# Dense graph attention in chunks: two of each unit's five leaky-ReLU bends move from VectorE to GpSimd

## The chip, the cores and the metric

The kernel runs on one core of a Trainium2 chip. The core has TensorE (PE), VectorE (DVE), ScalarE (ACT), GpSimd (POOL) and SyncE (SP), which issues most of the DMAs. The metric is the device time of one execution in microseconds, as the median of several runs. The profile is of one execution of its own.

## The reference, cut to what matters

Two graph layers with 3125 nodes, 128 features and 103125 edges, each followed by a residual and a layer norm. The change touches the second layer, an attention over the edges:

```python
h_att = features @ Watt_w + Watt_b
a1, a2 = (a[:d], a[d:])
e = leaky_relu(h_att[src] @ a1 + h_att[dst] @ a2, 0.2)
e = e - max(e)
exp_e = exp(e)
denom = segment_sum(exp_e, dst)
alpha = exp_e / (denom[dst] + 1e-09)
h_msg = features @ W1_w + W1_b
h_neigh = segment_sum(h_msg[src] * alpha, dst)
sum_h = features + h_neigh
prod_h = features * h_neigh
out = leaky_relu(sum_h + prod_h @ W2_w + W2_b, 0.2)
x = layernorm(x + out)
```

With s1 the score of a source node and s2 that of a destination, the weight of a pair is exp(leaky_relu(s1 + s2) - max).

## The kernel before

The kernel is written engine by engine: each stage is a block with one instruction list per engine, and semaphores order the lists. The stages follow one another: `prep` (constants, node products), `rank` (places of the edges, lines 435 to 631), `conv` (the first layer over edges, with POOL issuing indirect DMAs), `ranges` and `count` (a dense table of how many edges join each pair of nodes), `nodes` (end of the first layer), `peak` (the maximum of the scores) and `last` (the attention and the end, from line 1757).

In `last` the attention is computed densely over all pairs of nodes. The 3125 nodes are 25 tiles. Destinations stand in five chunks c of five tiles of 126, sources in five groups h of five tiles of 128. A unit is one pair (c, h), 25 in all, in the order of c and within it of h; n counts them. A unit's weights are a tile `wgt` of 128 rows (a source each) by 5 (destination tile) by 5 (source tile k) by 126. There are three such buffers. For each unit:

- DVE "bends" (`bend`, L1887): for each k, the larger of 0.2 s2 - 0.8 s1 and s2, over 128 x 630. `s2_slope` holds 0.2 s2 (L1894), `s1_back` is -0.8 s1, one number per row. The s1 left out of the maximum enters in the exponential. A bend waits until the matmuls of the unit that had the buffer before, n-3, are done (`a_used`).
- ACT takes the exponentials (L1833), five of 128 x 630, with a bias per row. It waits for `z_done`, which the last of the unit's bends raises.
- DVE takes the smaller of the weight and 1 and multiplies by the table of counts `c_in` (L1903), 128 x 3150 in one instruction; SP loads `c_in` into three buffers.
- PE does 25 matmuls (L1952) of the weights with the messages and a column of ones, summed over h in `ps_wh`.

DVE's order is written out: `bend(n+1)` stands ahead of unit n's product. The end of chunk c-1 is put between the units of chunk c. After the product of h=1 comes `average` (L1849 to L1856: denominators, reciprocal, five scalings out of PSUM), after that of h=2 `mix` (L1864, L1866), after that of h=3 `finish_rows` (L1873 to L1539: the outer leaky ReLU, residual, statistics). PE transposes (`turn`) behind h=1 and computes the output products (`output`, L1941 to L1943) behind h=2; ACT's `slope` (L1827) stands behind the exponentials of h=2 and so ahead of those of h=3. After the last chunk come its own average, mix, finish and the normalisation of all rows.

POOL has no work in `last`. In `rank` it makes constants with fills and selections (L482 to L499) while DVE prepares the window masks (L511 to L516).

Of the kernel before, what the change touches and what calls it, by code (L numbers as in the profile page):

```python
# [10 lines left out]
ALU = mybir.AluOpType  # L11
# [3 lines left out]
P = 128  # L15
# [6 lines left out]
Q = 126  # L22
QN = NB * Q
CQ = CB * Q
# [24 lines left out]
HG = 5  # L49
# [16 lines left out]
SLOPE = 0.2  # L66
# [3 lines left out]
def build(nc, a, out):  # L70
    ctx = ExitStack()
    with ctx:
# [3 lines left out]
        def sem(name):  # L76
            return ctx.enter_context(nc.semaphore(name))
# [4 lines left out]
        def dram(name, shape, dt=F32):  # L82
            return nc.dram_tensor(name, shape, dt).ap()
# [4 lines left out]
        h_rows = h_table.rearrange("n (k d) -> (n k) d", d=D)  # L88
        dst16 = dram("dst16", [EP], I16)
        cf_parts = dram("cf_parts", [3, TQ * D], BF16)  # L90

        passed = sem("passed")

# [111 lines left out]
        with ExitStack() as prep:  # L205
            def tmp(name, shape, dt=F32):
                return prep.enter_context(nc.sbuf_tensor(name, shape, dt))
# [32 lines left out]
            block = prep.enter_context(nc.Block())  # L240
# [191 lines left out]

        with ExitStack() as rank:
            def tmp(name, shape, dt=F32):
                return rank.enter_context(nc.sbuf_tensor(name, shape, dt))
# [24 lines left out]
            over = tmp("over", [1, RMAX])  # L462
            extra_r = tmp("extra_r", [1, 1])

            made = sem("r_made")
            rk = sem("rk")
            rank_mm = sem("rank_mm")
            own_mm = sem("own_mm")
            own_done = sem("own_done")
            own_sum = sem("own_sum")  # L470

            def span_of(b):
                return b * P, min(P, NT - b * P)
# [4 lines left out]
            block = rank.enter_context(nc.Block())  # L478
# [109 lines left out]
            def _(pe):  # L588
# [31 lines left out]
                for b in range(TB):  # L620
                    t0, n = span_of(b)
                    for k in range(OB):
# [7 lines left out]
                                                  first_2[:, t0:t0 + n], start=False, stop=True, skip_group_check=True)  # L630
                        mm.then_inc(own_mm, 1)

        with ExitStack() as conv:
# [109 lines left out]
            block = conv.enter_context(nc.Block())  # L746
# [366 lines left out]
        s2_b = loan[:, 0:QN]  # L1113
# [3 lines left out]
        s1_back = sb("s1_back", [P, NB])  # L1117
# [19 lines left out]
        with ExitStack() as ranges:  # L1137
# [35 lines left out]
            made = sem("made")  # L1173
# [4 lines left out]
            block = ranges.enter_context(nc.Block())  # L1178
# [125 lines left out]
        with ExitStack() as count:  # L1304
# [101 lines left out]
            block = count.enter_context(nc.Block())  # L1406
# [350 lines left out]
        with ExitStack() as last:  # L1757
# [2 lines left out]

            c_in = tmp("c_in", [P, 3, CB, HG, Q])
            s2_slope = tmp("s2_slope", [P, QN])
            wgt = tmp("wgt", [P, 3, CB, HG, Q])
            denom = tmp("denom", [Q, CB])
            inv = tmp("inv", [Q, CB])
# [9 lines left out]
            c_here = sems("c_here", 3)  # L1775
            sloped_s2 = sem("sloped_s2")
            z_done = sem("z_done")
            e_done = sem("e_done")
            w_done = sem("w_done")
            a_used = sem("a_used")  # L1780
# [20 lines left out]
                return ps_wh[0:Q, c % 2, b // 3, b % 3 * MR:b % 3 * MR + n]  # L1801

            block = last.enter_context(nc.Block())

            @block.sync
            def _(sp):
# [15 lines left out]
            @block.scalar  # L1822
            def _(act):
                def slope(c):
                    act.wait_ge(y_mm, c + 1)
                    need(act, steep_done, c)
                    nc.scalar.activation(sloped[:, :, :], ps_d_flat[0:Q, 0:CB * P].rearrange("p (b d) -> p b d", d=D),  # L1827
                                         ACT.Copy, scale=SLOPE).then_inc(slope_done, 1)

                for n, (c, h) in enumerate(UNITS):  # L1830
                    act.wait_ge(z_done, n + 1)
                    for k in range(HG):
                        e = nc.scalar.activation(wgt[:, n % 3, :, k, :], wgt[:, n % 3, :, k, :], ACT.Exp,  # L1833
                                                 bias=s1_less[:, h * HG + k:h * HG + k + 1])
                    e.then_inc(e_done, 1)
                    if c and h == 2:
                        slope(c - 1)
                slope(NC - 1)
                act.wait_ge(var_done, NC)
                nc.scalar.activation(ln_std[0:Q, :], ln_var[0:Q, :], ACT.Sqrt).then_inc(std_done, 1)  # L1840

            @block.vector
            def _(dve):
                def average(c):

                    dve.wait_ge(a_used, (c + 1) * HB)
                    for k, n in ((0, 3), (1, 2)):
                        dens = ps_wh[0:Q, c % 2, k, 0:n * MR].rearrange("p (b m) -> p b m", m=MR)[:, :, D]
                        ins = nc.vector.tensor_scalar(denom[:, k * 3:k * 3 + n], dens, 1e-9, None, ALU.add)  # L1849
                    ins.then_inc(den_done, 1)  # L1850
                    dve.wait_ge(den_done, c + 1)
                    nc.vector.reciprocal(inv[:], denom[:]).then_inc(inv_done, 1)
                    dve.wait_ge(inv_done, c + 1)
                    need(dve, nt_mm, c)
                    for b in range(CB):
                        ins = nc.vector.tensor_scalar(neigh[:, b, :], num(c, b, D), inv[:, b:b + 1], None, ALU.mult)  # L1856
                    ins.then_inc(neigh_done, 1)

                def mix(c):

                    dve.wait_ge(nt_mm, c + 1)
                    need(dve, y_mm, c)
                    x = x1_t[:, c * CQ:(c + 1) * CQ].rearrange("p (b n) -> p b n", n=Q)
                    nc.vector.tensor_tensor(prod[:].rearrange("p (b n) -> p b n", n=Q), slots(ps_v_flat, P, Q), x,  # L1864
                                            ALU.mult)
                    nc.vector.tensor_tensor(total[:].rearrange("p (b n) -> p b n", n=Q), slots(ps_v_flat, P, Q), x,  # L1866
                                            ALU.add).then_inc(mix_done, 1)

                def finish_rows(c):

                    dve.wait_ge(slope_done, c + 1)
                    need(dve, y_done, c)
                    nc.vector.tensor_tensor(steep[:, :, :], ps_d_flat[0:Q, 0:CB * P].rearrange("p (b d) -> p b d", d=D),  # L1873
                                            sloped[:, :, :], ALU.max).then_inc(steep_done, 1)
                    dve.wait_ge(steep_done, c + 1)
                    nc.vector.tensor_tensor(y[:, c * CB:(c + 1) * CB, :], steep[:, :, :],  # L1876
                                            x1[0:Q, c * CB:(c + 1) * CB, :], ALU.add).then_inc(y_done, 1)
                    dve.wait_ge(y_done, c + 1)
                    stats(dve, y, st, mv, c, stat_done, aggr_done).then_inc(var_done, 1)

                def bend(n):

                    c, h = UNITS[n]
                    if n >= 3:
                        dve.wait_ge(a_used, n - 2)
                    for k in range(HG):
                        ins = nc.vector.scalar_tensor_tensor(  # L1887
                            wgt[:, n % 3, :, k, :],
                            s2_slope[:, c * CQ:(c + 1) * CQ].rearrange("p (t n) -> p t n", n=Q),
                            s1_back[:, h * HG + k:h * HG + k + 1],  # L1890
                            s2_b[:, c * CQ:(c + 1) * CQ].rearrange("p (t n) -> p t n", n=Q), ALU.add, ALU.max)
                    ins.then_inc(z_done, 1)

                nc.vector.tensor_scalar(s2_slope[:], s2_b, SLOPE, None, ALU.mult).then_inc(sloped_s2, 1)  # L1894
                dve.wait_ge(sloped_s2, 1)
                bend(0)
                for n, (c, h) in enumerate(UNITS):
                    if n + 1 < len(UNITS):
                        bend(n + 1)
                    dve.wait_ge(c_here[n % 3], (n // 3 + 1) * 16)  # L1900
                    dve.wait_ge(e_done, n + 1)
                    w = wgt[:, n % 3, :, :, :].rearrange("p t h n -> p (t h n)")
                    nc.vector.scalar_tensor_tensor(w, w, 1.0, c_in[:, n % 3, :, :, :].rearrange("p t h n -> p (t h n)"),  # L1903
                                                   ALU.min, ALU.mult).then_inc(w_done, 1)
                    if c and h == 1:
                        average(c - 1)
                    if c and h == 2:
                        mix(c - 1)
                    if c and h == 3:
                        finish_rows(c - 1)  # L1910
                average(NC - 1)
                mix(NC - 1)
                finish_rows(NC - 1)
                dve.wait_ge(std_done, 1)
                nc.vector.reciprocal(ln_rstd[0:Q, :], ln_std[0:Q, :]).then_inc(rstd_done, 1)
                dve.wait_ge(rstd_done, 1)
                for c in range(NC):
                    for b in range(CB):
                        k = c * CB + b
                        ins = nc.vector.tensor_scalar(y[:, k, :], y[:, k, :], ln_mean[0:Q, k:k + 1],  # L1920
                                                      ln_rstd[0:Q, k:k + 1], ALU.subtract, ALU.mult)
                    ins.then_inc(norm_done, 1)
# [75 lines left out]
```

## Time and profile before

| | us |
|---|---|
| median of 3 runs | 2275.48 (2273.65 to 2278.62) |
| the profiled execution | 2280.65 |
| its span, first to last instruction | 2278.9 |
| PE busy in the span | 1457.8 |
| DVE busy | 1405.5 |
| ACT busy | 805.0 |
| POOL busy | 813.8 |
| `last`, from 1982.0 to the end of the span | 296.9 |

The busy times are sums over all the stages, which differ in what they use. Engine names in the rows: PEld is TensorE's weight load; DVE, ACT, POOL, SP as above, with a q for an engine's queue. A line such as L1887 is a line of the kernel before. A 32-bit float matmul shows as two records, so a unit's 25 matmuls are x50.

### The profile page before, as it was taken

To read this page: it belongs to the slowest core of one execution; us is meant where nothing else is said; L and a number is where in the kernel's file an instruction comes from. 1 tells how busy PE (TensorE), PEld (TensorE's weight loads), DVE (VectorE), ACT (ScalarE), POOL (GpSimd) and SP (SyncE) were. 2 spreads that over 40 slices of the span, in tenths; PEclk is the share of its full clock that TensorE was granted. 3 is DMA by queue.
4 is the path that set the end of the run, shared out by engine and by line. 5 is a ranking of instruction groups with operands and counts; after the bars stand their busy time and mean duration, and the time that the engine had idled before them with its cause. 6 is when DMAs were issued, how large, how long until landed. Compare 5 with 4: busy or idle time off the path is not lost. (4 is left out here: it accounts for less than half of the span.)

```text
span 2278.9 us, 33599 instructions
## 1 busy us (share of the span) xinstructions
PE 1457.8 (64%) x9052; PEld 1115.9 (49%) x9052; DVE 1405.5 (62%) x3127; ACT 805.0 (35%) x1341; POOL 813.8 (36%) x838
## 2 busy tenths in 40 slices
PE   6275666667776877767873655566665681087774
PEld 4133333446564666645663554354443450087764
DVE  1696444456664766656663334499994318998774
ACT  1004444444444444545451000077773100143331
POOL 0203777777777777777776000000000000000000
PEclk9999878889888988889886886688886555598886
DMA  3102233255553655546552542033343000164431
GB/s 122 44 1 73 85 90 91 85 154 150 151 151 109 173 149 148 154 123 157 149 153 84 131 123 72 0 143 164 149 171 114 0 1 0 73 212 163 150 114 29
DMA packets 216535, 250.84 MB, mean 110 GB/s; under 512 B 32755, under 2 KB 168083, under 8 KB 213112
## 3 DMA queue, kind: packets, MB, share of 16 engines
q1 hardware_dynamic: 188960, 194.98, 30.1%
q0 software_dynamic: 25856, 53.42, 6.8%
q10 hardware_dynamic: 1624, 1.24, 0.2%
q8 instruction: 53, 0.87, 0.2%
q14 instruction: 42, 0.34, 0.0%
HBM read 149.02 MB, written 100.53 MB: 110 GB/s over the span
## 5 line engine op out<-in xcount | busy, mean ns | idle before, releaser
L1093 POOL DMA_INDIRECT edge_rows<-x_rows,pos_now x808 | 797.6, 987 | 350.6 <-issue 201.9
L869 PEld LDWEIGHTS ps_d<-back_one,back 128*128 128x128 f32 x1380 | 195.0, 215 | 269.9 <-DVE back_one L981 189.6
L869 PE MATMUL ps_d<-back_one,back 128*128 128x128 f32 x1380 | 209.2, 306 | 180.7 <-DVE agg_t L999 134.6
L928 ACT ACTIVATE h_edge<-ps_wh 128x512 f32<-128x512 f32 x202 | 120.4, 596 | 453.6 <-PE ps_wh L860 452.2
L966 DVE COPY pos_now<-pos 128x4 int32 (+1 forms) x202 | 36.3, 180 | 389.9 <-DMA edge_rows<-x_rows,pos_now 389.9
L860 PE MATMUL ps_wh<-wf,filt 128*128 128x128 f32 x1616 | 268.3, 318 | 5.8 <-DVE filt L960 4.9
L860 PEld LDWEIGHTS ps_wh<-wf,filt 128*128 128x128 f32 x1616 | 235.3, 224 | 14.4 <-DVE filt L960 12.9
L836 PE MATMUL ps_v<-f_t,wf 128*128 128x512 f32 x404 | 230.0, 654 | 14.7 <-DMA f_t<-in_f_t 14.7
L971 DVE SCALAR_TENSOR_TENSOR x_rows<-ps_wh,w_col,h_edge 128x128 f32<-128x128 f32 x808 | 226.7, 342 | 5.0 <-ACT h_edge L928 4.9
L1952 PE MATMUL ps_wh<-loan,wgt 128*126 128x129 f32 x1250 | 164.8, 299 | 76.2 <-DVE wgt L1903 76.1
L1952 PEld LDWEIGHTS ps_wh<-loan,wgt 128*126 128x126 f32 x1250 | 160.9, 212 | 80.0 <-DVE wgt L1903 79.9
L896 PE MATMUL ps_d<-tail_one,back 128*128 128x128 f32 x570 | 95.8, 346 | 89.3 <-DVE tail_one L1035 89.1
L1392 DVE TENSOR_TENSOR oh_key<-key,iota_key 128x1350 bf16<-128x1350 bf16 x175 | 148.9, 851 | 0.0
L918 ACT ACTIVATE sp_abs<-ps_v 128x512 f32<-128x512 f32 x202 | 120.6, 597 | 73.2 <-PE ps_v L836 72.6
L849 PE MATMUL ps_wh<-cf,ones 128*128 128x512 bf16 x202 | 89.7, 444 | 83.1 <-DVE x_rows L971 83.1
L960 DVE SCALAR_TENSOR_TENSOR filt<-ps_v,sp_log 128x512 f32<-128x512 f32 x202 | 137.7, 682 | 4.0 <-ACT sp_log L923 3.9
L896 PEld LDWEIGHTS ps_d<-tail_one,back 128*128 128x128 f32 x570 | 92.1, 257 | 92.9 <-DVE tail_one L1035 92.9
L1387 DVE TENSOR_TENSOR oh_lo<-lo,iota_lo 128x1152 bf16<-128x1152 bf16 x175 | 130.7, 747 | 0.0
L923 ACT ACTIVATE sp_log<-sp_exp 128x512 f32<-128x512 f32 x202 | 127.3, 630 | 6.4
L920 ACT ACTIVATE sp_exp<-sp_abs 128x512 f32<-128x512 f32 x202 | 127.2, 630 | 6.5
L1587 POOL MEMSET room<- 128x50 f32 x1 | 0.1, 140 | 332.4 <-POOLq L1304 332.4
L1833 ACT ACTIVATE wgt<-wgt,s_less 128x630 f32<-128x630 f32 x125 | 91.6, 813 | 72.9 <-DVE wgt L1887 72.9
(317 smaller groups left out, 2153.3 us busy)
## 6 DMA issues: line engine op xcount, KB each, us to landing
back<-edge_rows SPq DMA_DIRECT2D x75, 645.0 KB
c_tab<-room SPq DMA_DIRECT2D x25, 1575.0 KB, 5.2
c_in<-c_tab SPq DMA_DIRECT2D x25, 1575.0 KB, 6.6
dst_bc<-dst SPq DMA_DIRECT2D x101, 252.0 KB
back<-edge_rows SPq DMA_DIRECT2D x25, 580.5 KB
edge_rows<-x_rows,pos_now POOLq DMA_INDIRECT x808
f_t<-in_f_t SPq DMA_DIRECT2D x101, 80.0 KB
h_win<-h_table SPq DMA_DIRECT2D x101, 31.5 KB
```

The costliest lines, as they stand in the source:

```text
L836: nc.tensor.matmul(ps_v[:, j, :], wf1[:], f_t[:, u, j * HALF:(j + 1) * HALF], start=True, stop=True).then_inc(v_done[j], 1)
L860: mm = nc.tensor.matmul(ps_wh[:, j, 0, q * D:(q + 1) * D], filt[:, j, q * P:(q + 1) * P], wf2[:], start=False, stop=True, skip_group_check ...
L869: mm = nc.tensor.matmul(acc, back[:, u, k, 0:D], back_one[:, k, :], start=k == k0, stop=k == k1 - 1)
L896: mm = nc.tensor.matmul(ps_d[:, n % 2, 0:P], back[:, n % 2, k, 0:D], tail_one[:, n % 2, k, :], start=k == 0, stop=k == KS[s] - 1)
L920: nc.scalar.activation(sp_exp[:], sp_abs[:], ACT.Exp, scale=-1.0).then_inc(exp_done, 1)
L923: nc.scalar.activation(sp_log[:, j, :], sp_exp[:], ACT.Ln, bias=1.0).then_inc(log_done[j], 1)
L960: nc.vector.scalar_tensor_tensor(filt[:, j, :], ps_v[:, j, :], 0.0, sp_log[:, j, :], ALU.max, ALU.add).then_inc(filt_done[j], 1)
L971: ins = nc.vector.scalar_tensor_tensor(x_rows[:, u, j, q, 0:D], ps_wh[:, j, 0, q * D:(q + 1) * D], w_col[:, bass.ds(t + q, 1)], h_edge[:, ...
L1093: pool.indirect_dma_start(table[s], bass.IndirectOffsetOnAxis(pos_now[:, u, j, q:q + 1], 0), x_rows[:, u, j, q, :], None).then_inc(added[u ...
L1387: nc.vector.tensor_tensor(oh_lo[:, buf, :, :].rearrange("p g (n u) -> p g n u", u=2), lo2[:, at, :].unsqueeze(2).to_broadcast([P, GP, P // ...
L1392: return nc.vector.tensor_tensor(oh_key[:, buf, :, :].rearrange("p g (n u) -> p g n u", u=2), key2[:, at, :].unsqueeze(2).to_broadcast([P, ...
L1952: mm = nc.tensor.matmul(num(c, b, D + 1), wgt[:, n % 3, b, k, :], msg_sb[:, h * HG + k, 0:D + 1], start=h == 0 and k == 0 and b % 3 == 0, ...
```

## The change

POOL gets an instruction list in `last`. For k = 0 and 1 of each unit it makes the bend in two steps: the maximum of 0.8 s2 (a new tile `s2_rest`, made once by DVE) with `s1_back`, and then the sum with `s2_slope`. DVE makes k = 2, 3, 4 as before. ACT takes k = 2, 3, 4 first, and waits for POOL's `z_pool` ahead of k = 0. POOL waits for the same `a_used` as DVE, and for its own maximum (`z_part`) ahead of the sum.

The new list needs two more semaphores. Six of `rank` are therefore allocated singly, cleared and freed at the end of `rank`, with a barrier of all engines behind it.

```diff
+        def stage_sems(held_here, name, n=1):
+            for k in range(n):
+                held_here.append(nc.alloc_semaphore(name=f"{name}{k}"))
+            return held_here[-n:] if n > 1 else held_here[-1]
+
+        def clear_stage(held_here):
+            nc.clear_and_free_semaphores(held_here)
+            nc.all_engine_barrier()
...
-            made = sem("r_made")
+            made = stage_sems(rank_sems, "r_made")
...
+        clear_stage(rank_sems)
...
+            s2_rest = tmp("s2_rest", [P, QN])
...
+            @block.gpsimd
+            def _(pool):
+                pool.wait_ge(sloped_s2, 2)
+                for n, (c, h) in enumerate(UNITS):
+                    if n >= 3:
+                        pool.wait_ge(a_used, n - 2)
+                    s2 = slice(c * CQ, (c + 1) * CQ)
+                    for k in range(2):
+                        nc.gpsimd.tensor_scalar(wgt[:, n % 3, :, k, :],
+                                                s2_rest[:, s2].rearrange("p (t n) -> p t n", n=Q),
+                                                s1_back[:, h * HG + k:h * HG + k + 1], None, ALU.max).then_inc(z_part, 1)
+                    for k in range(2):
+                        pool.wait_ge(z_part, n * 2 + k + 1)
+                        ins = nc.gpsimd.tensor_tensor(wgt[:, n % 3, :, k, :], wgt[:, n % 3, :, k, :],
+                                                      s2_slope[:, s2].rearrange("p (t n) -> p t n", n=Q), ALU.add)
+                    ins.then_inc(z_pool, 1)
...
                     act.wait_ge(z_done, n + 1)
-                    for k in range(HG):
+                    for k in (2, 3, 4, 0, 1):
+                        if k == 0:
+                            act.wait_ge(z_pool, n + 1)
...
                         dve.wait_ge(a_used, n - 2)
-                    for k in range(HG):
+                    for k in range(2, HG):
...
                 nc.vector.tensor_scalar(s2_slope[:], s2_b, SLOPE, None, ALU.mult).then_inc(sloped_s2, 1)
+                nc.vector.tensor_scalar(s2_rest[:], s2_b, 1.0 - SLOPE, None, ALU.mult).then_inc(sloped_s2, 1)
                 dve.wait_ge(sloped_s2, 1)
                 bend(0)
```

## Rows read from the trace of the kernel before

**Rows 1.** Stretches: from:to, us; busy PE, PEld, DVE, ACT, POOL; clock, DMA, GB/s

```profile
2026.20:2033.50 7.30, 5.77 (x50) 5.58 (x50) 7.30 (x7) 3.70 (x6) 0.00 (x0) 1.00 0.65 223
...
2079.20:2083.00 3.80, 3.71 (x19) 3.71 (x20) 3.80 (x6) 0.40 (x1) 0.00 (x0) 0.57 0.70 208
```

**Rows 2.** The chain of waits that ended last: start us, us, what

```profile
1991.70 3.45 DVE wgt L1903
1995.19 8.72 PE ps_wh L1952 x50
...
2040.75 0.15 DVE denom L1849 x2
...
2042.53 3.93 DVE wgt L1887 x5
2046.46 3.36 DVE wgt L1903
...
2065.07 3.44 DVE wgt L1903
2068.51 0.74 DVE steep L1873
...
2071.96 3.92 DVE wgt L1887 x5
...
2079.29 7.45 PE ps_wh L1952 x50
...
2099.83 3.36 DVE wgt L1903
2103.24 7.44 PE ps_wh L1952 x50
...
2115.74 0.70 ACT sloped L1827
2116.45 3.56 ACT wgt L1833 x5
```

**Rows 3.** Instructions in order of time: start, us, what [idle before <-releaser]

```profile
1982.00 1.80 DVE L1894 TENSOR_SCALAR s_slope<-loan 128x3150 f32<-128x3150 f32 x1 [0.30 <-PEq L1688]
...
2003.93 4.02 DVE L1887 SCALAR_TENSOR_TENSOR wgt<-s_slope,s_back,loan 128x630 f32<-128x630 f32 x5 [1.52 <-PE ps_wh L1952]
...
2033.53 5.77 PE L1952 MATMUL ps_wh<-loan,wgt 128*126 128x129 f32 x50 [1.51 <-DVE wgt L1903]
```

**Rows 4.** Who waited for whom, 1982 to 2247: us, times, longest

```profile
DVE wgt L1903 <- ACT wgt L1833: 44.4, 4, 11.6
```

**Rows 5.** Groups of POOL instructions: busy us, mean ns | idle before

```profile
L493 POOL TENSOR_SCALAR_AFFINE_SELECT sel_w<-sel_w 57x3200 bf16<-57x3200 bf16 x1 | 3.0, 3023 | 0.0
...
L1189 POOL TENSOR_SCALAR_AFFINE_SELECT anti<-anti 128x128 f32<-128x128 f32 x1 | 0.3, 294 | 0.1
```

**Rows 6.** The rank stage, DVE and POOL in order of time

```profile
81.33 0.59 DVE L511 TENSOR_SCALAR lo_i<-src_col 128x808 int32<-128x808 int32 x1 [11.05 <-PEq L205]
...
81.52 3.16 POOL L484 MEMSET sel_w<- 57x3200 bf16 x1
81.84 4.39 DVE L512 TENSOR_SCALAR hi_i<-src_col 128x808 int32<-128x808 int32 x1
...
85.04 0.77 POOL L487 MEMSET first<- 57x808 bf16 x1
...
86.77 3.60 DVE L514 CAST hi_bf<-hi_i 128x808 bf16<-128x808 int32 x1
86.92 3.02 POOL L493 TENSOR_SCALAR_AFFINE_SELECT sel_w<-sel_w 57x3200 bf16<-57x3200 bf16 x1
```

**Rows 7.** Line 516 alone: durations min/median/max ns

```profile
L516 DVE TENSOR_SCALAR win<-hi_bf x25: 352/362/3079, 90.4 to 99.8; 128x808 bf16<-128x808 bf16 x25
```

**Rows 8.** Groups of DVE instructions over the whole span

```profile
L981 DVE TENSOR_TENSOR back_one<-back_lo,iota_f 128x640 f32<-128x640 f32 x138 | 113.4, 822 | 2.4
...
L1876 DVE TENSOR_TENSOR y<-steep,room 126x640 f32<-126x640 f32 x5 | 4.1, 825 | 0.2
```

More of the change, by code:

```diff
@@ L430, in _ @@
                         left = cf_left
+        rank_sems = []
         with ExitStack() as rank:
@@ L463, in build @@
             extra_r = tmp("extra_r", [1, 1])
-            made = sem("r_made")
[L466 to L470, printed above, removed]
+            made = stage_sems(rank_sems, "r_made")
+            rk = stage_sems(rank_sems, "rk")
+            rank_mm = stage_sems(rank_sems, "rank_mm")
+            own_mm = stage_sems(rank_sems, "own_mm")
+            own_done = stage_sems(rank_sems, "own_done")
+            own_sum = stage_sems(rank_sems, "own_sum")
             def span_of(b):
@@ L1777, in build @@
             z_done = sem("z_done")
+            z_part = sem("z_part")
+            z_pool = sem("z_pool")
             e_done = sem("e_done")
```

## The prediction

> **What bounds the kernel now.** I read the table of stretches first, then the chain of waits, the order of instructions where the chain points, and the list of waits. Unit n below is the n-th of the 25 pairs (c, h) of the dense attention; w(n) is its product L1903, m(n) its 25 matmuls.
>
> In the stretch of the first chunk the table shows DVE busy for all of 7.30 us, PE for 5.77, ACT for 3.70 and the DMA engines for 0.65 of their time [rows 1]: DVE bounds a unit. The chain says with what: five bends 3.93, one product 3.36 [rows 2], together 7.29. m(n) takes 5.77 at the full clock [rows 3], so PE waits for DVE.
>
> The list of waits shows the other half: DVE waits 44.4 us in four pieces for ACT [rows 4], once in each of the chunks 1 to 4, ahead of the h=3 product. The chain shows why [rows 2]: after w(12) (ends 2103.2) PE does m(12), 7.44, then the previous chunk's output up to 2115.7, ACT the slope, 0.70, and only then the five exponentials, 3.56; w(13) follows at 2120.1, 16.9 us after w(12). Nothing that DVE saves counts there. Between such waits, from w(8) at 2065.1 to the end of w(12) at 2103.2, DVE is busy for all of 38.1 us: five products 17.0, four bend groups 15.7, finish_rows 3.4 (2068.5 to 2072.0), average 1.8 (2040.75 to 2042.53) [rows 2].
>
> So a faster bend is worth something in chunk 0 and in three stretches of four bend groups each. After the last wait no bend is left.
>
> **The change part by part.**
>
> *Removed from DVE:* two of five bends. 3.93/5 = 0.786 each [rows 2], so 1.57 per unit; a bend group becomes 2.36, a unit's DVE work 5.72.
>
> *Added to DVE:* s2_rest, the shape of the 1.80 us scaling [rows 3]. Unit 0 would hide it if POOL's part arrives no sooner, see below.
>
> *The rank stage:* its semaphores are freed, with a barrier. A stage boundary costs 0.30 in front of the scaling [rows 3]. The clearing has no row: I take 1.0 in all, bounds 0.3 and 3.
>
> *ACT* makes the same five exponentials, the two of POOL last. Nothing is added; it has 3.6 us of slack per unit [rows 1].
>
> *POOL's work, P per unit.* Its instructions that read and write SBUF are selections: 294 ns at 128 elements, 3023 at 3200 [rows 5]; the line through them is 0.18 + 0.888 ns per element, 0.74 for 630. I take 0.74 for a maximum. The sum has two inputs; no row has one on POOL. Low bound: as one input, 0.74, P = 3.0. If the inputs come one after the other: 0.18 + 2x0.56 = 1.30, P = 2x0.74 + 2x1.30 = 4.1, which I take. High bound: the per-row number also costs a stream and each of two waits on z_part 0.25 (an estimate from the 0.30 of a stage boundary [rows 3]): 5.7. The Trainium skill (GPSIMD Engine Reference, Elementwise — side-by-side cycle accounting) gives 4497 ns for such a sum over 2048 elements; an estimate from it is 1.38 for 630 and P = 4.2, which would add 1 to 2 us to the sum. No run here shows it yet.
>
> P alone is below DVE's 5.72 and PE's 5.77. The question is whether POOL works beside DVE. In the rank stage they did not [rows 6]: hi_i (L512) has the shape of lo_i (L511), which took 0.59, and took 4.39. It was waiting from 81.84 through four POOL fills in a row, and ended at 86.23, 0.42 after the last of them (85.04 + 0.77). hi_bf (L514) took 3.60 while POOL's 3.02 us selection ran, although it had been issued before it. The first of the 25 win instructions took 3079 ns, the median 362 [rows 7]. One instruction excludes the other to its end, and POOL's next goes ahead of a waiting DVE instruction unless POOL itself waits for something.
>
> Those DVE instructions have one SBUF input. The bends and the product have two, and no row shows one beside a POOL instruction that reads SBUF. Against: DVE's L981, two inputs of 640 elements, averages 822 ns beside POOL's DMA issues, as L1876 does with POOL idle, 825 [rows 8]; but those issues need not read SBUF. I take exclusion.
>
> The Trainium skill speaks against this change (SBUF — State Buffer, Who interferes with whom): a DVE instruction with two SBUF inputs and a GpSimd instruction that reads SBUF keep each other out for a whole instruction. Every bend, every product and all four POOL instructions of a unit are of those kinds. By it POOL's 4.1 us are added to DVE's 5.72; without it the sum would be that of rival 1.
>
> *Chunk 0 with exclusion.* Scaling and s2_rest end at 1985.7. DVE starts one bend; at 1986.5 POOL takes over. Units 0 to 2 wait for no matmul, and nothing inside a unit makes POOL pause (z_part of its first maximum is up while the second runs). So it goes on for 3x4.1 = 12.3, to 1998.8, as the four fills did. DVE's other two bends end at 2000.4, ACT's five exponentials at 2004.1, w(0) starts at 2004.2 instead of 1991.7 [rows 2]: +12.5. If POOL and DVE took turns, w(0) would start about 1996: +4.3. I take 12.5.
>
> From bend(3), which waits for m(0) (8.72 at the low clock [rows 2]), to w(7) the kernel before needs 2003.93 to 2046.4 = 42.5 [rows 2, 3]. Now: six bend groups 14.2, five products 16.8, and POOL's units 3 to 8, 6x4.1 = 24.6, less the 1.8 of average that POOL may use (its tensor is in PSUM), plus average 1.8: 55.6, +13. With five POOL units ahead of w(7) it is +9. I take 13. Chunk 0: +25; bounds +13 (turns, +9) and, at P = 5.7, +40.
>
> *Three later stretches.* In the 16.9 us wait POOL has room for three units, and three buffers allow no more: behind w(13) it has made 13 to 15. Unit 16 needs m(13), 17 needs m(14), 18 needs m(15). All three fall between w(13) and w(17), where DVE has 31.8 left (38.1 - 6.3). Average hides 1.8. 31.8 + 12.3 - 1.8 = 42.3, +4.2. With two POOL units it is +0.1, with four (unit 19 slips in before w(17)) +8.3. I take 4.2, three times: +13.
>
> *Clock and PE.* m(n) then waits about 4 us per unit. After PE's wait for w(9), ahead of 2079.29, the granted clock was 0.57 for 3.8 us [rows 1], most of it at the 1.2 GHz level, and m(9) took 7.45 [rows 2]; that fits in a unit of 9.9. The output follows m(12) at once, as now. I count nothing; if the first long wait becomes like the others, it adds 1.7.
>
> *Sum.* 25 + 13 + 1 = +39. The profiled execution took 2280.65 (span 2278.9 and 1.75 around it), so 2319.7 on its scale; it lies 5.2 above the median of the runs, 2275.48. Forecast: 2275.48 + 39 = 2314.5, say 2315.
>
> **Rivals.**
>
> *1. POOL and DVE work side by side (faster).* Place: the read of two inputs; it decides if L1887 keeps its 0.79 us pace while POOL runs. For: the L981 row, and P = 4.1 under 5.72. w(0) starts at 1985.8 + 4.1 + two exponentials 1.4 = 1991.4, as before: s2_rest is hidden. Then PE bounds: 5.8 to 7.5 per unit, w(7) at about 2038.9 (-7.5). The later stretches shrink by 6.3 less a wait of 0.8 for PE: -5.5 each. -7.5 - 16.5 + 1 = -23: 2252. The DMA share would be 0.65x7.3/5.8 = 0.82, still below 1.
>
> *2. Exclusion is partial.* If only half of POOL's time excludes DVE (2.05 of 4.1), the start loses 6, the rest of chunk 0 gains 9.4 by its six bend groups and loses 12.3 less 1.8, and a stretch comes to -6.3 + 6.1 - 0.9 = -1: 6 + 1 - 3 + 1 = +5, 2280 within 5. Nothing in the rows is excluded by halves.
>
> *3. No exclusion, but POOL is far slower than its selections.* w(7) needs eight POOL units: 1985.8 + 8P + 1.4, at P = 10 2067, +21. In a later stretch POOL starts unit 16 with the end of m(13), 3.4 + 7.5 = 11 us in, has 17 at 31 and lets w(17) start at 33 instead of 34.7: -2 each. 21 - 6 + 1 = +16, 2291; it decides from P about 9. Against: no POOL instruction of the rows is slower than 1 ns per element.
>
> **Chances.** Exclusion 0.73 (mean +39; own range +18 to +70, so 2293 to 2345, from the low and high P and the two ways to take turns); rival 1 0.18; rival 2 0.06; rival 3 0.03. A change under 0.2% (4.6 us) is what a measurement here can't tell from none. Slower 0.73 + 0.03 less a little: 0.75; faster 0.18 and a part of rival 2: 0.19; same 0.06. To leave out no more than 2 in 10 the range takes most of exclusion, rival 2, rival 3 and the weaker half of rival 1: 2262 to 2342.
>
> **What the profile after would show.** Exclusion: L1887's mean above 0.87 with single ones of several us in front of which POOL was at work, and some of L1903 over 3.43; w(0) about 12 us late and, ahead of it, one long POOL run; a DVE that shows busy nearly throughout chunk 0. Rival 1: L1887 and L1903 unchanged, PE at 5.8 per unit. P by the start-to-start distances of POOL's instructions. The 16.9 us waits stay about as they are in every case. The sum is wrong if POOL lets DVE in between its instructions, or does its units in the waits rather than between them.

## The result: slower by 1.4%

| | before | after |
|---|---|---|
| median of the runs, us | 2279.31 (8 runs, 2273.65 to 2285.62) | 2309.84 (8 runs, 2304.53 to 2318.35) |
| span of the profiled execution | 2278.9 | 2308.8 |
| first instruction of `last` | 1982.00 | 1983.37 |

The ratio is 1.0137, with a 95% interval of 1.0116 to 1.0158: 31 us, where 39 were forecast. The lines of `last` have moved: the bend is L1921, the product L1938, the exponential L1867, POOL's maximum L1828 and its sum L1833, the matmuls L1987.

The starts of the products w(n) cut the 29.9 us of the two spans into parts (before: rows of L1903, after: rows of L1938):

| stretch | before | after | difference |
|---|---|---|---|
| up to the start of `last` | 1982.00 | 1983.37 | +1.4 |
| start of `last` to w(0) | 9.70 | 13.51 | +3.8 |
| w(0) to w(7), chunk 0 | 54.68 | 73.03 | +18.35 |
| w(7) to w(8), first long wait | 18.69 | 20.35 | +1.7 |
| w(8) to w(12) | 34.68 | 37.03 | +2.35 |
| w(13) to w(17) | 34.68 | 36.80 | +2.1 |
| w(18) to w(22) | 34.49 | 36.75 | +2.3 |
| the other three long waits, together | 60.92 | 59.40 | -1.5 |
| w(23) to the end | 49.06 | 48.56 | -0.5 |

The chain of waits of the kernel after (start us, us, what) answers to [rows 2]:

```profile
1986.98 5.21 POOL wgt L1828 x2
1992.19 3.01 POOL wgt L1833 x2
1995.21 6.84 POOL wgt L1828 x2
2002.05 3.59 POOL wgt L1833 x2
2005.64 6.85 POOL wgt L1828 x2
2012.48 3.59 POOL wgt L1833 x2
...
2054.24 3.60 POOL wgt L1833 x2
2057.87 1.55 ACT wgt L1867 x2
```

In chunk 0 nothing but POOL stands on it: two maxima 6.84, two sums 3.6, 10.44 us a unit without a gap. Before, DVE's 7.3 set a unit [rows 1]. One unit of it in order of time (start, us, what, in brackets the idle time before and its releaser):

```profile
2016.06 6.86 POOL L1828 TENSOR_SCALAR wgt<-s_rest,s_back 128x630 f32<-128x630 f32 x2
2016.11 3.68 ACT L1867 ACTIVATE wgt<-wgt,s_less 128x630 f32<-128x630 f32 x5 [6.75 <-POOL wgt L1833]
2017.76 3.44 DVE L1938 SCALAR_TENSOR_TENSOR wgt<-wgt,c_in 128x3150 f32<-128x3150 f32 x1 [2.84 <-ACT wgt L1867]
2021.12 4.24 DVE L1921 SCALAR_TENSOR_TENSOR wgt<-s_slope,s_back,loan 128x630 f32<-128x630 f32 x3
...
2022.89 3.63 POOL L1833 TENSOR_TENSOR wgt<-wgt,s_slope 128x630 f32<-128x630 f32 x2
```

DVE, which bounded this stretch, now waits 2.84 us in the unit, for ACT, and ACT 6.75 for POOL. DVE's three bends take 4.24 where three alone take some 2.4. Single instructions of POOL show what they contain (the second maximum of unit 1 beside the first; the brackets are empty since POOL is never idle):

```profile
1995.19 1.85 POOL L1828 TENSOR_SCALAR wgt<-s_rest,s_back 128x630 f32<-128x630 f32 x1
1997.02 5.03 POOL L1828 TENSOR_SCALAR wgt<-s_rest,s_back 128x630 f32<-128x630 f32 x1
1996.88 3.44 DVE L1938 SCALAR_TENSOR_TENSOR wgt<-wgt,c_in 128x3150 f32<-128x3150 f32 x1 [4.31 <-ACT wgt L1867]
```

The first ran while DVE was idle, 1.85. The second began 0.14 after DVE's product and took 5.03, that is 1.85 and 3.2, nearly the whole product. The product was not lengthened. The groups and the list of waits, from 1983 on:

```profile
L1828 POOL TENSOR_SCALAR wgt<-s_rest,s_back 128x630 f32<-128x630 f32 x50 | 159.1, 3191 | 263.5 <-DVE s_rest L1929 246.1 <-PE ps_wh L1987 17.4
L1921 DVE SCALAR_TENSOR_TENSOR wgt<-s_slope,s_back,loan 128x630 f32<-128x630 f32 x75 | 100.3, 1391 | 2.7 <-PE ps_wh L1987 2.7
L1833 POOL TENSOR_TENSOR wgt<-wgt,s_slope 128x630 f32<-128x630 f32 x50 | 93.4, 1887 | 0.0
```

```profile
ACT wgt L1867 <- POOL wgt L1833: 89.2, 14, 6.8
DVE wgt L1938 <- ACT wgt L1867: 68.7, 14, 10.8
```

DVE's 75 bends are busy for 100.3 us; the 125 of before were busy for 100.2. The bends that the change takes from DVE come back as longer bends; the experiments show that sharing makes them longer. DVE's wait for ACT grew from 44.4 in four pieces [rows 4] to 68.7 in fourteen.

The rank boundary: in the kernel before, L585 starts at 183.69 and the next stage's first fill at 185.94; after:

```profile
184.62 0.58 DVE L596 CAST pos<-pos_f 128x808 int32<-128x808 f32 x1
...
187.29 1.76 DVE L1033 MEMSET f_t<- 128x2048 f32 x1 [2.09 <-issue]
```

2.25 became 2.67: clearing and barrier cost 0.42. The other 0.93 was there ahead of it, before the boundary is reached.

The very start, where POOL was forecast to run on through three units:

```profile
1986.80 1.65 DVE L1921 SCALAR_TENSOR_TENSOR wgt<-s_slope,s_back,loan 128x630 f32<-128x630 f32 x2
1986.98 3.12 POOL L1828 TENSOR_SCALAR wgt<-s_rest,s_back 128x630 f32<-128x630 f32 x1 [246.07 <-DVE s_rest L1929]
1988.37 1.32 DVE L1921 SCALAR_TENSOR_TENSOR wgt<-s_slope,s_back,loan 128x630 f32<-128x630 f32 x1
```

POOL's first maximum took 3.12 where it takes 1.85 alone, and three bends were done within it, the third held up by half a microsecond.

### The profile page after: what moved, and what is told of

The parts are those of the page before. It is cut to its first block and busy times, and to the rows that moved or that the text cites. A ratio compares the mean times of both kernels' runs of the same rounds, so it can differ in the third digit from the quotient of the medians.

```text
span 2308.8 us, 33663 instructions
## 1 busy us (share of the span) xinstructions
PE 1464.6 (63%) x9052; PEld 1119.5 (48%) x9052; DVE 1408.9 (61%) x3078; ACT 805.2 (35%) x1341; POOL 1064.8 (46%) x938
## 5 line engine op out<-in xcount | busy, mean ns | idle before, releaser
L1828 POOL TENSOR_SCALAR wgt<-s_rest,s_back 128x630 f32<-128x630 f32 x50 | 159.1, 3191 | 263.5 <-DVE s_rest L1929 246.1
L872 PE MATMUL ps_wh<-wf,filt 128*128 128x128 f32 x1616 | 263.0, 313 | 5.5 <-DVE filt L972 4.6
L1987 PE MATMUL ps_wh<-loan,wgt 128*126 128x129 f32 x1250 | 177.0, 313 | 93.6 <-DVE wgt L1938 93.6
L1987 PEld LDWEIGHTS ps_wh<-loan,wgt 128*126 128x126 f32 x1250 | 172.8, 225 | 97.7 <-DVE wgt L1938 97.7
L1867 ACT ACTIVATE wgt<-wgt,s_less 128x630 f32<-128x630 f32 x125 | 92.0, 812 | 121.1 <-POOL wgt L1833 89.2
```

The source lines that it names most:

```text
L872: mm = nc.tensor.matmul(ps_wh[:, j, 0, q * D:(q + 1) * D], filt[:, j, q * P:(q + 1) * P], wf2[:], start=False, stop=True, skip_group_check ...
L1828: nc.gpsimd.tensor_scalar(wgt[:, n % 3, :, k, :], s2_rest[:, s2].rearrange("p (t n) -> p t n", n=Q), s1_back[:, h * HG + k:h * HG + k + 1] ...
L1987: mm = nc.tensor.matmul(num(c, b, D + 1), wgt[:, n % 3, b, k, :], msg_sb[:, h * HG + k, 0:D + 1], start=h == 0 and k == 0 and b % 3 == 0, ...
```

## The experiments

Theory A: a DVE instruction with two SBUF inputs and a POOL instruction hold each other up. Theory B: they do not, and POOL is simply slow. All ratios are to the kernel before, run on the same chip. The cuts of the code leave out some lines, marked by dots.

**psum_product.** DVE's product takes its second input from PSUM.

```diff
+            def flat_ps(n):
+                return ps_wh[:, 1 - n // HB % 2, 1, 260:386].unsqueeze(1)
...
-                    nc.vector.scalar_tensor_tensor(w, w, 1.0, c_in[:, n % 3, :, :, :].rearrange("p t h n -> p (t h n)"),
+                    nc.vector.scalar_tensor_tensor(w, w, 1.0, flat_ps(max(n - 1, 0)).to_broadcast([P, CB * HG, Q]),
...
```

> The changed kernel, but DVE's product takes its second input from PSUM (a constant zero) instead of the counts in SBUF; it leaves the counts out of the computation, though they are still loaded. Theory A (a DVE instruction with two SBUF inputs and a POOL instruction keep each other out): the product no longer holds POOL up, so POOL's unit falls from 10.44 us to its own 6.3 plus one to three bends, 7.1 to 8.7; chunk 0 from the product of unit 0 to that of unit 7 falls from 73 to 50 to 61 us, the time to 2280 to 2300. Theory B (POOL's instructions are merely slow, 10.4 us a unit of their own): nothing changes, 2305 to 2315.

Measured: 2262.91, ratio 0.9927 (0.9911 to 0.9944). The unit in chunk 0 is 7.25 us (products at 2011.90, 2019.15, 2026.40). POOL's unit is in theory A's range; the time is below it, since the three later stretches shrink to 31.1, 29.5 and 31.3 us, which the expectation had not counted. Theory B is out. The groups:

```profile
L1832 POOL TENSOR_SCALAR wgt<-s_rest,s_back 128x630 f32<-128x630 f32 x50 | 105.7, 2125 | 285.4 <-DVE s_rest L1934 246.5 <-PE ps_wh L1992 38.9
...
L1925 DVE SCALAR_TENSOR_TENSOR wgt<-s_slope,s_back,loan 128x630 f32<-128x630 f32 x75 | 84.9, 1185 | 0.9 <-PE ps_wh L1992 0.9
```

The maximum falls from 3191 to 2125 ns. The bends, which still have two SBUF inputs, fall from 1391 only to 1185, where 868 is their time alone.

**psum_both.** The bends too.

```diff
...
-                            s2_b[:, c * CQ:(c + 1) * CQ].rearrange("p (t n) -> p t n", n=Q), ALU.add, ALU.max)
+                            flat_ps(max(n - 2, 0)).to_broadcast([P, CB, Q]), ALU.add, ALU.max)
...
```

> As psum_product, and the bends of DVE too take their second input from PSUM, so that no DVE instruction of a unit has two SBUF inputs; the counts and the upper branch of the bend are left out of the computation. Theory A: POOL's unit is its own 6.3 us, L1921 goes back to 0.8 us a piece, PE or POOL bound a unit, and the time is 2250 to 2265, below the kernel before. Theory B: 2305 to 2315.

Measured: 2250.92, ratio 0.9886 (0.9869 to 0.9902), near the forecast of rival 1 (2252). What bounds a unit in chunk 0 is POOL, though, where rival 1 had PE. The groups:

```profile
L1832 POOL TENSOR_SCALAR wgt<-s_rest,s_back 128x630 f32<-128x630 f32 x50 | 92.3, 1858 | 290.1 <-DVE s_rest L1934 246.2 <-PE ps_wh L1992 43.9
...
L1837 POOL TENSOR_TENSOR wgt<-wgt,s_slope 128x630 f32<-128x630 f32 x50 | 69.6, 1415 | 0.0
L1925 DVE SCALAR_TENSOR_TENSOR wgt<-s_slope,s_back,ps_wh 128x630 f32<-128x630 f32 x75 | 60.6, 864 | 1.8 <-PE ps_wh L1992 1.8
```

The bend is back at 864 ns, and POOL's own times can be read, in pairs:

```profile
2019.21 3.69 POOL L1832 TENSOR_SCALAR wgt<-s_rest,s_back 128x630 f32<-128x630 f32 x2
...
2022.87 2.78 POOL L1837 TENSOR_TENSOR wgt<-wgt,s_slope 128x630 f32<-128x630 f32 x2
...
2025.64 3.68 POOL L1832 TENSOR_SCALAR wgt<-s_rest,s_back 128x630 f32<-128x630 f32 x2
```

From maximum to maximum 6.43 us: a maximum 1.84, a sum 1.39. That is P by itself. Beside a DVE with two SBUF inputs it was 10.44.

**psum_before.** The control: the same two edits in the kernel before.

> The control: the kernel before, with the same PSUM inputs for product and bends (the same parts of the computation left out), no POOL work. Both theories: within 0.3% of the kernel before, 2272 to 2286; if it differs, the other two are to be read against it.

Measured: 2278.97, ratio 1.0000 (0.9987 to 1.0013). The PSUM input by itself, and what it leaves out, changes nothing that these runs resolve, so the two runs above stand.

**side_pool.** The reverse: nobody depends on POOL, and only the sharing is left.

```diff
-                    for k in (2, 3, 4, 0, 1):
-                        if k == 0:
-                            act.wait_ge(z_pool, n + 1)
+                    for k in range(HG):
...
-                    for k in range(2, HG):
+                    for k in range(HG):
...
-                        nc.gpsimd.tensor_scalar(wgt[:, n % 3, :, k, :],
+                        nc.gpsimd.tensor_scalar(spare[:, :, k, :],
...
```

> DVE makes all five bends as before; POOL makes the same four instructions per unit into a spare tile that nobody reads or waits for (s2_slope in the place of s2_rest). What POOL costs here it costs by sharing alone. Theory A: DVE is held up by 3 to 6 us per unit, L1921's mean goes from 0.87 to 1.2 or more, L1938's over 3.5, 2310 to 2380. Theory B: the time of the kernel before, 2272 to 2286, and DVE's instructions unchanged.

Measured: 2335.74, ratio 1.0242 (1.0217 to 1.0267). The groups of 1982 to 2250, and four instructions in a row:

```profile
L1920 DVE SCALAR_TENSOR_TENSOR wgt<-s_slope,s_back,loan 128x630 f32<-128x630 f32 x112 | 133.3, 1253 | 0.0
...
L1936 DVE SCALAR_TENSOR_TENSOR wgt<-wgt,c_in 128x3150 f32<-128x3150 f32 x21 | 81.1, 3860 | 32.0 <-ACT wgt L1866 32.0
```

```profile
2021.47 3.43 DVE L1936 SCALAR_TENSOR_TENSOR wgt<-wgt,c_in 128x3150 f32<-128x3150 f32 x1
2021.92 4.27 POOL L1833 TENSOR_TENSOR spare<-spare,s_slope 128x630 f32<-128x630 f32 x1
2024.82 2.04 DVE L1920 SCALAR_TENSOR_TENSOR wgt<-s_slope,s_back,loan 128x630 f32<-128x630 f32 x1
2026.15 1.96 POOL L1833 TENSOR_TENSOR spare<-spare,s_slope 128x630 f32<-128x630 f32 x1
```

The sum (1.39 alone) waits for the rest of the product and takes 4.27; the next bend (0.87) waits for the sum and takes 2.04. The unit is 10.66 us (products at 2010.81, 2021.47, 2032.13): DVE's 7.28 lost 3.4, POOL's 6.43 lost 4.2. It is not all one after the other, which would be 13.7: 3.0 us overlap. So the exclusion is partial: of POOL's 6.43 us DVE loses about half. The product holds POOL up for nearly its whole length; bends and POOL's instructions overlap in part. Why they do was not tested.

**side_fill.** What kind of POOL instruction excludes? The kernel is the one before, with the change's freed semaphores and barrier, and POOL only fills.

```diff
+                    ins = nc.gpsimd.memset(spare[:, :], 1.0)
+                    ins.then_inc(z_pool, 1)
...
```

> As side_pool, but in the place of the four instructions POOL makes one fill of 6300 bf16 elements per unit, about 6.2 us, into the spare tile: it writes SBUF and reads nothing. Theory A1 (what excludes is the read of SBUF by POOL against the second input of DVE, as the skill has it): no cost, 2272 to 2286, L1921's kind at 0.87. Theory A2 (any POOL instruction that works on SBUF excludes DVE, as the fills of the rank stage did): like side_pool or worse, 2320 to 2400. Theory B, no exclusion, fell already.

Measured: 2280.22, ratio 1.0014 (0.9999 to 1.0029): no change clear of noise. So the boundary of the rank stage, which this kernel has too, is not where the 31 us come from.

```profile
L1826 POOL MEMSET spare<- 128x6300 bf16 x25 | 133.7, 5347 | 341.1 <-DVE s_slope L1919 244.7 <-PE ps_wh L1977 96.3
...
L1912 DVE SCALAR_TENSOR_TENSOR wgt<-s_slope,s_back,loan 128x630 f32<-128x630 f32 x125 | 100.2, 869 | 1.2 <-PE ps_wh L1977 1.1
```

5.35 us of fills per unit leave the bend at 869 ns. A POOL instruction that only writes does not disturb these. The Trainium skill (SBUF — State Buffer, Who interferes with whom) makes this distinction, and the run agrees.

**pool_one.** One bend of five on POOL.

```diff
-                    for k in range(2):
+                    for k in range(1):
...
-                    for k in range(2, HG):
+                    for k in range(1, HG):
```

> The changed kernel with one bend of five on POOL and four on DVE. By exclusion with the measured POOL times (1.84 for a maximum, 1.39 for a sum, 3.2 a unit): DVE's own 3.15 + 3.36 and some 2 us of waits, 8 to 9 us per unit in chunk 0 instead of 7.3, the later stretches even: 2280 to 2295, slower than before, faster than the change. If POOL as the last in each unit's chain were the matter and not the sharing, POOL at 3.2 would hide: 2265 to 2272.

Measured: 2288.9, ratio 1.0049 (1.0022 to 1.0077), inside the range expected by exclusion. In the profiled execution, the quickest of the five (2277.58), w(0) to w(7) take 58.3 us, against 54.7 and 73.0.

```profile
L1921 DVE SCALAR_TENSOR_TENSOR wgt<-s_slope,s_back,loan 128x630 f32<-128x630 f32 x100 | 113.1, 1190 | 0.1
```

One bend fewer per unit, and DVE's bends are busy for 113.1 us in place of 100.2. Here POOL does wait (108.4 us for PE) and is not the bound: it is DVE that is held up. One bend moved costs 0.5%; two cost 1.4%.

**slope_late** and **slope_late_after.** The chain of before pointed to the long waits, so ACT's `slope` and DVE's `finish_rows` go behind h=4, in the kernel before and in the changed one.

```diff
-                    if c and h == 2:
+                    if c and h == 4:
                         slope(c - 1)
...
-                    if c and h == 3:
+                    if c and h == 4:
                         finish_rows(c - 1)
```

> The kernel before, without the change, with ACT's slope of the chunk before put behind the exponentials of h=4 instead of h=2, and finish_rows behind the product of h=4 instead of h=3. The 10 us waits of DVE in the chunks 1 to 4 go, DVE has 43 us of work per chunk where it took 55: 2230 to 2245. If another wait takes their place, over 2260.

> The changed kernel with the same move of slope and finish_rows. The waits in which POOL worked unhindered are gone; POOL's unit of 10.4 us sets every unit, 5x10.4 = 52 us per chunk: 2285 to 2300, so that the price of the change grows from 1.4% to some 2.5% of slope_late. If POOL's work were limited by the waits' chain rather than by sharing, it would gain as much as slope_late: 2260 to 2270.

Measured: without POOL 2230.8, ratio 0.9794 (0.9767 to 0.9820); with POOL 2290.88, ratio 1.0060 (1.0041 to 1.0079). The first beats both kernels: DVE's product waits 0.5 us for ACT in place of 44.4.

```profile
L1903 DVE SCALAR_TENSOR_TENSOR wgt<-wgt,c_in 128x3150 f32<-128x3150 f32 x25 | 85.8, 3432 | 0.5 <-ACT wgt L1833 0.5
```

In the second ACT waits for POOL in every unit:

```profile
ACT wgt L1867 <- POOL wgt L1833: 152.8, 25, 6.8
```

The unit is 10.4 to 10.6 us in most places, in the later chunks too. Without the long waits POOL has hardly any undisturbed time, and the price of the change grows from 31 us to 60.

A version in which ACT makes some of the bends, and one with a faster form of POOL's maximum, were not tried.

## Why the prediction was right, and where it was not

**That sharing costs the time: shown. That one instruction excludes the other to its end: only in part.** Exclusion was taken from instructions of another kind [rows 6, 7] and a chance of 0.73. psum_both takes the sharing away and the change gains 1.1%; side_pool leaves only the sharing and costs 2.4%. Without sharing, the change takes 27 us off the kernel before (psum_both), where rival 1 had 23, though with POOL and not PE as the bound. Rival 3 fell: P is 6.4, below the 9 from which it decided. Rival 2, partial exclusion, had a chance of 0.06, since "nothing in the rows is excluded by halves". In side_pool DVE loses 3.4 us to 6.4 of POOL: that is rival 2's condition. Its time, 2280, did not come, as it was worked out with a P of 4.1. The analogy was weaker than the text made it. The fills of [rows 6] held up DVE instructions with one input, yet in side_fill fills hold up no bend; what excludes here takes a POOL that reads and, by psum_both, a DVE instruction with two SBUF inputs. What held up the instructions of the rank stage no run tested.

**P was mis-sized.** 1.84 for a maximum, not 0.74: the selections [rows 5] were a poor stand-in for a maximum with a per-row number. The sum was 1.39, not 1.30; the estimate of 1.38 from the Trainium skill (GPSIMD Engine Reference, Elementwise — side-by-side cycle accounting) agrees. P is 6.43 instead of 4.1, above the bound of 5.7. That the forecast of 39 came near the 31 is in part luck: POOL's work was larger than counted, and it excluded DVE for a smaller part of its time.

**Chunk 0 was forecast as +25 and came as +22.2, by two errors that cancel.** The start, +12.5, came as +3.8: POOL did not run on through three units, it took turns with the bends; its first maximum took 3.12 while DVE finished three of them. The "takes turns" bound, +4.3, was the right one. The rest, +13, came as +18.35. The unit was forecast as 5.72 + 4.1, which is 9.8 (it says 9.9), with DVE never idle; it is 10.44, 6.43 of POOL plus 4.0 of standing behind the product (3.2) and the bends (0.8). So the bound is POOL and not the two together, and DVE idles 2.84 us where the prediction had it busy throughout. POOL did not start this stretch three units ahead either: all seven units of it cost 10.44.

**The three stretches** were forecast as +4.2 each and came as +2.35, +2.1 and +2.3. The prediction's count fits the trace: when w(8) ends, POOL is done with units 8 to 10 but for the end of a sum. It does not meet DVE in the same way throughout: the pairs of maxima of units 9 and 10 take 4.25 and 3.68, nearly all in DVE's idle time, the others of the stretches 6.9 to 9.7. DVE was forecast to be busy throughout the stretch, with 12.3 of POOL's work added. From w(8) to w(12) it shows four bend groups and two waits:

```profile
2097.81 2.44 DVE L1921 SCALAR_TENSOR_TENSOR wgt<-s_slope,s_back,loan 128x630 f32<-128x630 f32 x3
...
2103.51 2.89 DVE L1921 SCALAR_TENSOR_TENSOR wgt<-s_slope,s_back,loan 128x630 f32<-128x630 f32 x3
...
2111.13 4.76 DVE L1921 SCALAR_TENSOR_TENSOR wgt<-s_slope,s_back,loan 128x630 f32<-128x630 f32 x3 [1.37 <-PE ps_wh L1987]
2116.89 3.44 DVE L1938 SCALAR_TENSOR_TENSOR wgt<-wgt,c_in 128x3150 f32<-128x3150 f32 x1 [1.01 <-ACT wgt L1867]
...
2122.03 5.33 DVE L1921 SCALAR_TENSOR_TENSOR wgt<-s_slope,s_back,loan 128x630 f32<-128x630 f32 x3
```

The groups take 15.4 us, where four like the first, which ran while POOL waited, would take 9.8. With the waits of 2.4 that is 8.1 us, against the 6.3 taken from DVE: most of the +2.35.

**The rest.** The barrier was 0.42 (taken as 1.0, bounds 0.3 and 3). The first long wait grew by 1.7, as named: its m(7) took 7.44 in place of 5.77. Another wait shrank by 1.6, so the clock cost nothing in the sum, as counted. Sum: 22.2 + 6.7 + 0.4 + 0.6 of the remaining lines is 29.9, against 39.

## What to carry to other kernels

Here work moved from DVE to POOL was not free of DVE, as POOL read SBUF and DVE's instructions had two SBUF inputs: 6.4 us of POOL work cost DVE 3.4 (side_pool) and itself became 10.4 (the kernel after). Before moving work, look at the operands of everything that DVE does in that stage, not at the idle time of POOL. And where the chain shows a bounding engine waiting 10 us at a time for a step that stands too early in another engine's list, moving that step (2.1% here) comes before splitting the work.

## What the runs showed of the hardware that was not expected

- The exclusion is not for whole instructions in every case. A unit of 7.28 of DVE and 6.43 of POOL took 10.66 beside each other, not 13.7. The Trainium skill (SBUF — State Buffer, SBUF: two separate sides) has the loser fully blocked for a whole instruction; the second maximum behind the product agrees (5.03), but three bends went by during one maximum of 3.12. The measurement decides: here not every such pair keeps each other out for a whole instruction.
- On POOL a maximum with a per-row number, one tensor input, takes 1.84 us for 128x630 and a sum of two tensors 1.39: more inputs were not slower.
